# Last layer of a graph network on one core: where VectorE reads what its one-hot matrices are made from

**Profiler page.** How to read it: one execution, slowest core, us unless ns; L and a number is a source line. 1 busy time by engine, 2 the same in 40 slices (tenths; PEclk the granted TensorE clock), 3 DMA queues, 4 the chain that set the end, 5 groups by cost and what they waited for, 6 DMA issues and landing times.

```text
span 2366.2 us, 44471 instructions
## 1 busy us (share of the span) xinstructions
PE 2075.7 (88%) x13062; PEld 1633.0 (69%) x13062; DVE 1468.7 (62%) x4334; ACT 1136.4 (48%) x2077; POOL 1655.9 (70%) x1666
## 2 busy tenths in 40 slices
PE   1489999999799999899999879899989889999987
PEld 0235555444378777487777658889988888888876
DVE  8878778877533333634444457667676667676764
ACT  4777777766487777687677532111111111111111
POOL 4477777777377777577766157777777777777775
PEclk9689999999899999999999979999999999999997
DMA  4389999898588778487787544434444444444432
GB/s 124 113 284 310 294 307 308 298 298 284 184 249 278 249 246 257 121 285 245 229 250 236 167 139 121 116 109 123 123 113 118 114 123 113 114 119 117 119 108 54
DMA packets 270042, 447.23 MB, mean 189 GB/s; under 512 B 34148, under 2 KB 219815, under 8 KB 263143
## 3 DMA queue, kind: packets, MB, share of 16 engines
q1 hardware_dynamic: 206680, 267.00, 37.0%
q0 software_dynamic: 55920, 114.62, 16.8%
q10 hardware_dynamic: 7200, 62.72, 6.7%
HBM read 363.79 MB, written 80.42 MB: 188 GB/s over the span
## 4 chain that ended last, share of the span: by engine, by line
POOL 36%; PE 33%; issue 14%; DVE 9%; DMA 3%; ACT 2%; DVEq 1%; POOLq 0%; ACTq 0%
POOL gath L844 35%; PE bank L1142 13%; PE bank L1150 6%; PE bank L1092 4%; PE bank L1111 3%; DMA gath<-table,src_sb 3%; PE bank L1192 2%; DVE region L1627 1%; PE bank L1177 1%; PE bank L1095 1%; PE bank L1114 1%; PE bank L1212 1%; ACT shared L967 1%; PE bank L1239 1%; PE bank L1161 1%
## 5 line engine op out<-in xcount | busy, mean ns | idle before, releaser
L844 POOL DMA_INDIRECT gath<-table,src_sb x1572 | 1555.3, 989 | 499.4 <-issue 457.7
L1142 PE MATMUL bank<-unit,halves 128*128 128x500 f32 x1960 | 509.3, 407 | 17.6 <-ACT unit L560 12.5
L560 ACT CAST unit<-region 128x500 fp32r<-128x500 f16 x840 | 453.7, 606 | 106.3 <-PE bank L1142 103.2
L1030 ACT ACTIVATE msg<-msg 128x384 f32<-128x384 f32 x277 | 145.2, 524 | 733.9 <-DVE msg L1670 679.2
L1192 PE MATMUL bank<-source_hot,last_halves 128*128 128x384 f32 x2352 | 494.8, 356 | 0.0
L930 ACT CAST shared<-bank 128x490 f32 x600 | 373.8, 623 | 142.7 <-PE bank L1114 108.5
L1142 PEld LDWEIGHTS bank<-unit,halves 128*128 128x128 f32 x1960 | 362.0, 193 | 92.6 <-ACT unit L560 21.8
L1698 DVE TENSOR_SCALAR source_hot<-source_f,source_col 128x384 fp32r<-128x384 f32 x1176 | 422.6, 422 | 2.1 <-PE bank L1192 1.4
L1192 PEld LDWEIGHTS bank<-source_hot,last_halves 128*128 128x128 f32 x2352 | 414.5, 196 | 3.8 <-issue 2.9
L1582 DVE TENSOR_TENSOR acc<-acc,bank 128x31 f32 (+1 forms) x548 | 105.3, 192 | 371.3 <-PE bank L1092 254.1
L1150 PE MATMUL bank<-region,parts 128*128 128x500 f16 x1176 | 318.1, 378 | 10.1 <-DVE dense_sum L1593 10.1
(11 more groups left out here) (164 smaller groups left out, 1686.6 us busy)
## 6 DMA issues: line engine op xcount, KB each, us to landing
region<-counts SPq DMA_DIRECT2D x196, 875.0 KB
counts<-shared ACTq DMA_DIRECT2D x50, 1225.0 KB
region<-in_edge_T SPq DMA_DIRECT2D x138, 384.0 KB
gath<-table,src_sb POOLq DMA_INDIRECT x1572
table<-shared SPq DMA_DIRECT2D x36, 256.0 KB, 2.3
table<-parts SPq DMA_DIRECT2D x12, 384.0 KB, 2.6
source_row<-in_src_row SPq DMA_DIRECT2D x24, 192.0 KB, 3.7
acc<-in_x SPq DMA_DIRECT2D x12, 256.0 KB, 5.1
```

The lines of the kernel that those rows point to most:

```text
L560: copy(units[h][:, :].rearrange("p (b n) -> p b n", b=RG), ring[:, q, :, h * G:(h + 1) * G]).then_inc(done, 1)
L844: pool.indirect_dma_start(out=(gath if l > 0 else gath_parts)[:, BT * place + j, :], out_offset=None, in_=table[l], in_offset=bass.Indirec ...
L1030: nc.scalar.activation(msg[:, n % NMSG], msg[:, n % NMSG], ACT.Silu).then_inc(msg_ready, 1)
L1142: mm = nc.tensor.matmul(sum_bank(ordinal), halves[:, hi, a, :], units[h][:, :], start=(hi == 0 and a == 0), stop=(hi == NTILE - 1 and a == 1))
```

**Starting point.**

| | us |
|---|---|
| median of 3 runs | 2372.09 |
| lowest and highest | 2362.65, 2381.28 |
| the profiled execution, its own time | 2367.98 |
| its span, first to last instruction | 2366.2 |
| last layer: first gather to the end of the last one | 1377.1 to 2351.8 |
| mean granted TensorE clock, share of full speed | 0.947 |

**Task.**

```
h         = relu(layernorm(x))                                     # 6250 x 128
messages  = silu(concat(h[src], edge_features) @ mw1 + mb1)        # 106250 x 128
aggregated = segment_sum(messages, dst, num_segments=6250)
updated   = silu(concat(h, aggregated) @ uw1 + ub1) @ uw2 + ub2
x         = x + h + updated
```

**Modification.**

`source_f` in SBUF is gone, and with it ScalarE's 24 conversions. Instead VectorE itself copies the 384 source numbers of a fetched block, converting them, from `source_row` into the first 384 columns of PSUM bank 6 (`source_seen`), waits for its own copy, and reads them from there for the 49 one-hots. Columns 384 to 414 of the same bank take the 31 column numbers for the destination one-hots (`iota_seen`), written once at the start of the last layer. For this bank 6 is taken from the edge products: they have three banks (3 to 5), and TensorE makes them two blocks ahead. The ring of source one-hots gets the room of `source_f` and grows from 10 to 12 tiles.

```diff
-AHEAD = 3
-EDGE_BANKS = 4
+AHEAD = 2
+EDGE_BANKS = 3
...
-NHOT = 10
+NHOT = 12
...
-        source_f = over("source_f", [P, 2, BT * P], F32, tail_at + 4 * NHOT * BT * P)
+        source_seen = bank[6][:, 0:BT * P]
+        iota_seen = bank[6][:, BT * P:BT * P + W]
...
             def load_sources(k):
 
                 n = FETCHED[k]
-                after(sp, source_f_ready, k - 1)
+                after(sp, source_seen_ready, k - 1)
...
-                        for k in fetch_starting(n + 3):
-                            after(act, source_hot_ready, NTILE * (k - 1))
-                            act.wait_ge(source_row_in[k % 2], 16 * (k // 2) + 16)
-                            nc.scalar.copy(source_f[:, k % 2], source_row[:, k % 2]).then_inc(source_f_ready, 1)
...
-                    nc.vector.tensor_tensor(onehot[:, n % HOTS], iota_w, b, ALU.is_equal).then_inc(onehot_ready, 1)
+                    among = iota_w if l < 3 else iota_seen.rearrange("p (o w) -> p o w", o=1).to_broadcast([P, BT, W])
+                    nc.vector.tensor_tensor(onehot[:, n % HOTS], among, b, ALU.is_equal).then_inc(onehot_ready, 1)
...
                         if h == 0:
-                            dve.wait_ge(source_f_ready, k + 1)
+                            dve.wait_ge(source_row_in[k % 2], 16 * (k // 2) + 16)
+                            after(dve, source_hot_ready, NTILE * k)
+                            nc.vector.tensor_copy(source_seen, source_row[:, k % 2]).then_inc(source_seen_ready, 1)
+                            dve.wait_ge(source_seen_ready, k + 1)
                         y = hot_number(k, h)
                         after(dve, source_hot_used, y - NHOT + 1)
-                        nc.vector.tensor_scalar(source_hot[:, y % NHOT, :], source_f[:, k % 2], source_col[:, h:h + 1], None,
+                        nc.vector.tensor_scalar(source_hot[:, y % NHOT, :], source_seen, source_col[:, h:h + 1], None,
                                                 ALU.is_equal).then_inc(source_hot_ready, 1)
...
                     left_edges(3)
+                    step(nc.vector.tensor_copy(iota_seen, iota_f[:, 0:W]))
```

More of the change, by code:

```diff
@@ L388, in gnn_kernel @@
         source_hot = over("source_hot", [P, NHOT, BT * P], F32R, tail_at)
-        assert tail_at + 4 * (NHOT + 2) * BT * P <= shared_at + 2 * 4 * 2 * CH
+        assert tail_at + 4 * NHOT * BT * P <= shared_at + 2 * 4 * 2 * CH
         source_row = over("source_row", [P, 2, BT * P], I32, shared_at + 4 * 4 * 2 * CH)
@@ L416, in gnn_kernel @@
         source_row_in = [sem(f"source_row_in{q}") for q in range(2)]
-        source_f_ready = sem("source_f_ready")
+        source_seen_ready = sem("source_seen_ready")
         source_hot_ready = sem("source_hot_ready")
```

**After the run.** New time over old: 0.9866, so faster.

The changed kernel takes 2338.18 us (median of 4 runs, 2336.84 to 2340.32) against 2370.87 us before (4 runs, 2362.65 to 2381.28). The ratio is 0.9866, with a 95% interval from 0.9838 to 0.9893: 1.3% faster. Forecast were 2344 us, faster, with 8 chances in 10 between 2333 and 2376.

A forecast was written before the change was run, and what follows sets the result against it. GpSimd's 759 gathers were taken to bound the last layer. 2367.98 - 26 = 2342 us for the profiled execution, which lay 4 us below the median, so 2344 us; 8 in 10 between 2333 and 2376.

The forecast's parts named there:

- GpSimd's gathers bound the layer: Last layer: it takes as long as GpSimd needs for 759 gathers, and everything else follows at its pace.
- 0.037 us of a gather come from the source one-hots and go; 26 us: Last layer's gathers: source one-hots slow each by 0.037 us, 27.1 us over 733; about 1 us stays, gain 26 us.
- The mechanism: VectorE's source one-hots beside gathers: its way of reading SBUF slows GpSimd, 0.037 us per gather; reading PSUM ends that.
- Rival C: Last layer: gathers stay slow from something else, such as DMA traffic; 2368 us, or 2372 in the median; chance 12%.
- 0.525 us for a one-hot from PSUM: VectorE's source one-hots: 0.40 us for elements plus 0.125 fixed, 0.525 us each, against some 0.34 before.
- Rival A: Source one-hots: pitch between 0.575 and 0.60 us, VectorE just holds the pace back, gain melts away; 2362 us; chance 17%.
- VectorE stays under GpSimd: Eleven blocks of the last layer: VectorE needs 35.0 us, GpSimd 37.5, so VectorE keeps 2.5 us.
- Banks, lead, ring and iota: nothing: Last layer: three edge banks, products two blocks ahead, twelve one-hot tiles and column numbers in PSUM change the time by nothing.
- TensorE needs some 34 us for eleven blocks, 36 at the granted clock: TensorE in the last layer: 31.7 us, some 34 with fetch and updates, 36 at granted 0.95; under GpSimd's 37.5.
- The time: Whole kernel: 2342 us for an execution like the profiled one, 2344 us for the median; chance 62%.
- did not slow the gathers: Destination one-hots in the last layer: they did not slow the gathers before, so reading PSUM brings no gain there.

The follow-up runs named there:

- the SBUF experiments: Kernel before, source one-hots still read from SBUF: with two SBUF inputs 2434.0 us, those inputs swapped 2433.0 us, one input laid out with holes 2341.7 us.
- every ninth block: Changed kernel, every ninth block fetched by products instead of every eleventh, one-hots from two inputs (one in PSUM), earlier copy out of bank 7: 2322.7 us, ratio 0.9804.

**Why the prediction was right.**

Step by step:

* *GpSimd's gathers bound the layer.* Right. Whatever changed their duration or their number changed the layer by as much, and 42 us more on VectorE moved nothing.
* *0.037 us of a gather come from the source one-hots and go; 26 us.* Right in size: 0.981 to 0.947 us, the layer 24.3 us shorter. The hold-ups beside source one-hots went altogether: from 1440 us on no gather takes 0.98 us or more. The 0.003 us that stayed are the level of the free gathers, 0.946 us in this profile and 0.942 in the one before; in those of three kernels close to it the mean is 0.945.
* *The mechanism.* It was put as "the way in which VectorE reads SBUF for them", and the SBUF experiments confirm that and sharpen it: two reads at once are what counts, and most held gathers wait for the end of the one operation that they meet. The mean of 0.037 us is small because one-hots fill 45% of VectorE's time and are short (0.33 us), so that what is left of one when a gather begins is little. Rival C, DMA traffic, is out: in the changed kernel traffic is as high as before (117 to 121 GB/s) and the gathers are fast.
* *0.525 us for a one-hot from PSUM.* Right to the third digit. It was built from a fixed part read off another operation with a scalar per partition and an element rate that fits two sizes. (Its two rows, 0.46 us for 384 elements and 0.60 for 512, give 1.09 ns an element and no more than 0.04 fixed if the line is drawn through them, but they are rounded to 0.01 us; the pitches of the two-input form, 0.165 for 93 and 0.468 for 384, give the 1.04 that was used.) Rival A's price of 0.595, a longer start for PSUM sources, did not come.
* *VectorE stays under GpSimd.* Right. 25 us of idle time were forecast for 880, 49 were found in 850: the gaps ahead of `add` shrank less (16.0 us left), and the cycle is 37.6 us rather than 37.5.
* *Banks, lead, ring and iota: nothing.* Right for banks and lead; for the ring shown by one profile. For iota the time is right and the reason wrong (below): about 1.4 us come from it.
* *TensorE needs some 34 us for eleven blocks, 36 at the granted clock.* Too high, without harm here. The 31.7 us were added up from iterations that hold fetch products already (those at L1192 between the sums of 1807 and 1813 us), and taken from a kernel that ran at the granted clock, so both additions counted something twice. With every ninth block TensorE did nine blocks, and the 49 one-hots' products of a fetched one, in 30.0 us.
* *The time.* 2344 forecast, 2338.2 measured. The layer gave 24.3 of the forecast 26. The rest of the 31 us between the profiles is the earlier start of the layer, by 6.8 us, of which the prediction knew nothing and which is not the change's. So the mechanism is worth some 24 to 26 us, and the 32.7 us between the medians hold some luck: kernels whose layers are as short (948 us) had ratios of 0.9872 to 0.9908 in the other comparisons, 22 to 30 us.

One sentence of the prediction is wrong. That destination one-hots "did not slow the gathers" was read from the last 25 us, where gathers take 0.944 us. They are short, 0.165 us in each block, and a gather is held up only if it begins at about the same moment: 15 of 709 in the kernel that differs from the changed one in this alone, too few for twenty gathers to show it. The same form at 384 elements, four or five in a row, is the worst neighbour of all.

**What to carry to other kernels.**

Where GpSimd issues gathers back to back and bounds a stage, look at which operands VectorE reads at the same time: a slower VectorE operation with a single stream from SBUF, or one with an input in PSUM, can be the better one as long as VectorE's sum over a cycle stays below GpSimd's. Sum each engine over one cycle to see who is next, and remember that buffers turn a small excess into a delayed one. A mean over hundreds of instructions can hide what single ones show: list those that took longer, and what another engine had just begun. And when two kernels differ by a few us, compare the stage that differs, from its first instruction to its last, before the whole.

**What the runs showed of the hardware.**

* A gather beside a run of one-hots with two SBUF inputs can take 2.76 us in place of 0.944: it ended 0.9 us after the run, not a share slower. In the mean over the layer the price was 0.136 us a gather, against 0.037 for the fast one-input form.
* A hold-up depends on the moment at which the gather begins. Beside destination one-hots of 0.165 us, all slow gathers began from 0.1 us after the start of the one-hot to 0.08 us before it, and ended 1.06 to 1.08 us after that start; the others took 0.94 to 0.97 us.
* Laying the input out as three pieces of 128 with a hole of one element behind each (and writing the output as three pieces too) took the one-input form from 0.42 to 0.604 us a piece. Which of the two did it was not tested apart.
* With 1.04 ns an element, the fixed part of a VectorE operation with a scalar per partition was about the same from SBUF in the slow form (pitch 0.52 us for 384 elements) and from PSUM (0.525): 0.12 to 0.125 us. Without the scalar it was 0.065 (pitch 0.468 with both inputs in SBUF).
* TensorE's granted clock in the stretch from 1400 to 1900 us was 0.95 of full speed before (busy 464.49 of 500 us) and 1.00 in the version with every ninth block, where it waited for almost nothing (busy 498.42). It was 1.00 in the changed kernel too, at 468.40 us busy. The expectation for every ninth block had taken full speed already, so the clock does not explain why TensorE's sum was too high.
